# Router selection, second norm and phase stage of a language-model tower: digits spread over the feed-forward loop, a turn that centres, and a grid sum on ScalarE

### What is the reference?

```python
h = tok(x)                                    # embedding, causal conv, projection
h = h + rnn(layernorm(h))                     # two layers, 64 x 128 chunks, 256 hidden
z = layernorm(h)                              # input of the selected feed-forward
w = z @ wr + br                               # router weight of each token
idx = top_k(w, 512)[:, :511]                  # 511 tokens of each sequence
y = gelu(z @ w1 + b1) @ w2 + b2               # only used where selected
h = h + z + (y * w  at idx, 0 elsewhere)      # "processed + x", and the residual
z = layernorm(h)
kp = tanh(gelu(z@Wk1+bk1)@Wk2+bk2) * freq*pi  # and the same for the queries
V = z @ Wv + bv
h = h + z + norm(real(sum(cumsum(exp(i kp) V) * exp(-i qp)))) @ Wo + bo
h = h + moe(layernorm(h))                     # 8 experts, top 2
```

### Which lines change?

- Search: the weights are laid out by eight matmuls with a 0/1 matrix (`candidate`) in place of the two trips through DRAM. The digit matmuls use bf16, each digit takes fewer VectorE instructions, and the eight digits are placed between the matmuls of the first five sequences. The place of a token among equal ones and the number above the threshold are summed in one PSUM tile by TensorE (`count_places`), and one comparison follows.
- Feed-forward: one GELU for both halves (1,024 columns). The turn of its result is a matmul with `cmat`, which subtracts the mean over the 64 features and adds their sum as a 65th column. ScalarE moves it out of PSUM, not VectorE; the router weight is multiplied in with the selection.
- Residual: `res` has a 65th column with the sum that was taken off, and holds centred rows after each norm, so that the second norm has no mean and no subtraction. The third stage adds the mean back (`mean_back`).
- Phase loop: the second norm of the first sequences is worked on inside the feed-forward loop. For each sequence both hidden halves and the values come before the second matmuls, in PSUM banks of their own. The loops of ScalarE, VectorE and TensorE are unrolled. For the first half of a sequence VectorE rounds with two instructions as before; for the second half ScalarE adds the grid constant (`s_grid`), and VectorE has one instruction.
- The gelu table is loaded ahead of the last turns of the recurrence. GpSimd prepares the bf16 and 0/1 matrices ahead of the recurrence.

```diff
-        res = sb("res", [P, NT, D])
-        yw = sb("yw", [P, NT, D])
+        res = sb("res", [P, NT, D + 1])
         wr = sb("wr", [P, NT])
...
         halves_one = sb("halves_one", [P, 2])
         order = sb("order", [P, NE, NE])
...
+        cmat = sb("cmat", [P, 2 * (D + 1)])
+        candidate = sb("candidate", [NT, TT, B, P // B])
+        groupb, trixb = sb("groupb", [P, P], BF16), sb("trixb", [P, P], BF16)
...
-        def mean_of(dve, link, r):
-            link(dve.reduce_sum(r.stat[:, 0, :], r.cur[:, :, :], AX.X))
-        def centre(dve, r, g):
-            dve.scalar_tensor_tensor(r.xc[:, :, :], r.each(0), -1.0 / D, r.cur[:, :, :], ALU.mult,
-                                     ALU.add).then_inc(g.centred, 1)
+        def mean_of(dve, link, r, total):
+            link(dve.reduce_sum(total, r.cur[:, :, :], AX.X))
+        def centre(dve, r, g, total):
+            dve.scalar_tensor_tensor(r.xc[:, :, :], total.unsqueeze(2).to_broadcast([P, r.n, D]), -1.0 / D,
+                                     r.cur[:, :, :], ALU.mult, ALU.add).then_inc(g.centred, 1)
...
                 dve.wait_ge(done.normal, m + 1)
-                dve.tensor_tensor(own, r.cur[:, :, :], r.nrm[:, :, :], ALU.add)
+                dve.tensor_tensor(own, r.xc[:, :, :], r.nrm[:, :, :], ALU.add)
...
-            sp.wait_ge(s_wtc, 1)
-            sp.dma_start(router_dram.rearrange("b (t p) -> (b t) p", p=P), wt[0:NT, :]).then_inc(s_wdram, 16)
-            sp.wait_ge(s_wdram, 16)
-            for b in range(B):
-                sp.dma_start(wall[b * 16:b * 16 + 16, :],
-                             router_dram[b:b + 1, :].partition_broadcast(16)).then_inc(s_wall, 16)
...
+            link(pool.tensor_copy(groupb[:, :], group[:, :]))
+            link(pool.tensor_copy(trixb[:, :], trix[:, :]))
+            for t in range(TT):
+                link(pool.tensor_copy(candidate[:, t, :, :], eye[0:NT, t:NT:TT].unsqueeze(2).to_broadcast([NT, B, P // B])))
             recurrence(pool, lambda e, g: rec_pool(e, link, g))
             for i, r in enumerate(halves_of):
                 root(pool, link, r, done, SUBS + i)
             pool.wait_ge(done.copied, SUBS + 2)
+            pool.memset(nrmw[:, :, D:D + 1], 0.0).then_inc(s_fcb, 1)
             pool.memset(cp[:, :, :], 0.0).then_inc(s_fcb, 1)
...
+            def second_rstd(b):
+                pool.wait_ge(s_var, b + 1)
+                link(pool.tensor_scalar(stat[:, 3, :], stat[:, 2, :], EPS, None, ALU.add))
+                pool.tensor_tensor(stat[:, 4, :], stat[:, 3, :], nhalf[:, :], ALU.pow).then_inc(s_rstd, 1)
+            for b in range(B):
+                second_rstd(b)
...
-            halves_scalar(act, done, SUBS, xt_by[:, :, T - UNIT:T], (bank[2], bank[3]), SUBS, lambda: None)
+            table(ACT.Gelu_apprx_tanh)
             act.wait_ge(s_prep, 4)
             unscale = {i: load_scale(i) for i in (S_FF1, S_KQ1, S_V, S_E1)}
             act.wait_ge(s_w[6], 16 * len(loads[6]))
-            table(ACT.Gelu_apprx_tanh)
+            halves_scalar(act, done, SUBS, xt_by[:, :, T - UNIT:T], (bank[2], bank[3]), SUBS, lambda: None)
             act.wait_ge(s_wt, 1)
             act.activation(wt[0:NT, :], bank[6][0:NT, P:2 * P], ACT.Copy).then_inc(s_wtc, 1)
...
+            def ff_gelu(b, m):
+                act.wait_ge(s_ff, 2 * b + m + 1)
+                if b >= 2:
+                    act.wait_ge(s_y, b - 1)
+                act.activation((gel, gp)[b % 2][:, :, m, :], banks[m][:, :].rearrange("p (h t) -> p h t", h=2),
+                               ACT.Gelu_apprx_tanh, bias=column(FF_B1 + m), scale=unscale[S_FF1]).then_inc(s_g, 1)
+            def ff_sum(b):
+                act.wait_ge(s_y, b + 1)
+                if b:
+                    act.wait_ge(s_yt, b)
                 act.activation(yt[:, :], bank[4][:, :], ACT.Identity, bias=column(FF_B2)).then_inc(s_yc, 1)
...
+            def ff_kept(b):
+                act.wait_ge(s_yt, b + 1)
+                act.activation(yw[:, b * TT:(b + 1) * TT, :].rearrange("p (h i) d -> p i h d", h=2), turned_sums,
+                               ACT.Copy).then_inc(s_ytr, 1)
+            def second_square(b):
+                act.wait_ge(s_xc, b + 1)
+                if b:
+                    act.wait_ge(s_var, b)
+                act.activation(sq[:, :, :], xc2[:, b % 2, :, 0:D], ACT.Square, scale=D ** -0.5).then_inc(s_sq, 1)
+            def second_high(b):
+                norm_high(act, b, b)
+            def second_copy(b):
+                norm_copy(act, xt[:, b * T:(b + 1) * T], bank[5], b)
+            def phase_gelu(b):
+                for half in range(2):
+                    act.wait_ge(s_kq, b * 2 + half + 1)
+                    if b:
+                        act.wait_ge(s_ph, b * 2 + half - 1)
+                    act.activation(gel[:, half, 0, :], bank[half][:, :], ACT.Gelu, bias=column(KQ_B1),
+                                   scale=unscale[S_KQ1]).then_inc(s_kqg, 1)
+            def phase_values(b):
+                act.wait_ge(s_v, b + 1)
+                act.activation(vv[:, span(b), :], tokens(bank[4][:, :]), ACT.Identity,
+                               scale=unscale[S_V]).then_inc(s_vr, 1)
+            def phase_tanh(b):
+                for half in range(2):
+                    act.wait_ge(s_ph, b * 2 + half + 1)
+                    if b:
+                        act.wait_ge(s_thr_r, b)
+                    act.activation(th[:, half, :], bank[2 + half][:, :], ACT.Tanh, bias=column(KQ_B2)).then_inc(s_th, 1)
+                act.wait_ge(s_th, 2 * b + 2)
+                act.activation(whole[:, 1, :], th[:, 1, :], ACT.Identity, bias=column(GRID)).then_inc(s_grid, 1)
+            ff_gelu(0, 0)
+            ff_gelu(0, 1)
+            for b in range(B - 2):
+                ff_gelu(b + 1, 0)
+                ff_sum(b)
+                ff_gelu(b + 1, 1)
+                ff_kept(b)
+            second_square(0)
+            ff_gelu(B - 1, 0)
+            second_square(1)
+            ff_sum(B - 2)
+            second_high(0)
+            ff_gelu(B - 1, 1)
+            ff_kept(B - 2)
+            ff_sum(B - 1)
+            second_square(2)
+            second_copy(0)
+            ff_kept(B - 1)
+            second_high(1)
             table(ACT.Gelu)
...
+            for b in range(B):
+                if 1 < b < B - 1:
+                    second_square(b + 1)
+                if b:
+                    phase_gelu(b - 1)
+                    if b > 1:
+                        second_high(b)
+                    phase_values(b - 1)
+                    phase_tanh(b - 1)
+                    second_copy(b)
+            phase_gelu(B - 1)
+            phase_values(B - 1)
+            phase_tanh(B - 1)
             table(ACT.Sin)
...
+            def ff_hidden(b, m):
+                if b:
+                    pe.wait_ge(s_g, 2 * b + m - 1)
+                for half in range(2):
+                    mm = on_norm(banks[m][:, half * 512:half * 512 + 512], W_FF1 + m * P, P, b, half)
+                mm.then_inc(s_ff, 1)
+            def ff_second(b, m):
+                if b and m == 0:
+                    pe.wait_ge(s_yc, b)
+                pe.wait_ge(s_g, 2 * b + m + 1)
+                for half in range(2):
+                    mm = pe.matmul(bank[4][half * D:(half + 1) * D, :], ffw2[:, m, :], (gel, gp)[b % 2][:, half, m, :],
+                                   start=(m == 0), stop=(m == KH - 1), skip_group_check=True)
+                if m == KH - 1:
+                    mm.then_inc(s_y, 1)
+            def ff_turned(b):
+                pe.wait_ge(s_yc, b + 1)
+                if b:
+                    pe.wait_ge(s_ytr, b)
+                else:
+                    pe.wait_ge(s_kept, 1)
                 for i in range(4):
...
+                    mm = pe.matmul(banks[3][:, i * 256:i * 256 + 2 * (D + 1)], yt[:, i * P:(i + 1) * P], cmat[:, :],
+                                   start=True, stop=True, skip_group_check=True)
                 mm.then_inc(s_yt, 1)
...
             def count_digit(i):
                 pe.wait_ge(s_enough, i + 1)
...
+                pe.matmul(bank[5][:, 0:1], groupb[:, :], enough, start=True, stop=True,
+                          skip_group_check=True).then_inc(s_digit, 1)
+            def spread_threshold():
+                pe.wait_ge(s_thr, 1)
+                pe.matmul(bank[5][:, 8:8 + B], ones32[:, :], thr8, start=True, stop=True,
+                          skip_group_check=True).then_inc(s_thr_all, 1)
+            def count_places():
+                own = bank[5][:, 128:192].rearrange("p (b t) -> p b t", t=TT)
+                pe.wait_ge(s_above, 1)
+                pe.matmul(bank[5][:, 128:192], trixb[:, :], equal, start=True, stop=False, skip_group_check=True)
+                for s in range(1, TT):
+                    pe.matmul(own[:, :, s:TT], ones[:, :], by_seq(equal)[:, :, 0:TT - s], start=False, stop=False,
+                              skip_group_check=True)
```

(196 more changed lines are left out.)

242 lines of the change are left out of this document (46 added, 196 removed).

### What does the profiler show before the change?

One profiled execution on the slowest core, in us unless ns is written; L12 is line 12 of the kernel. 1 busy time (PEld: TensorE's weight loads), 2 busy tenths in 40 slices (PEclk: granted clock), 3 DMA queues, 4 the chain that ended last, 5 costly groups with the idle time before them and its releaser, 6 DMA issues.

```text
span 1269.6 us, 63563 instructions
## 1 busy us (share of the span) xinstructions
PE 1165.8 (92%) x27015; PEld 957.8 (75%) x27015; DVE 724.8 (57%) x3291; ACT 812.8 (64%) x4662; POOL 127.9 (10%) x217
## 2 busy tenths in 40 slices
PE   3799999999999999999999999969367799899998
PEld 2699999999999999999999999963223488333332
DVE  7555455555555555555555444444678466778774
ACT  1466677777777777777777766647255777465654
POOL 4200000000000000000000000010011023111010
PEclk9555555555555555555555555559666799899999
DMA  4000000000000000000000000000000000000000
GB/s 136 8 8 9 13 9 9 9 12 9 8 13 9 9 9 13 9 9 8 5 5 4 5 4 4 5 2 19 0 1 0 1 1 2 1 9 17 10 18 17
DMA packets 20898, 13.87 MB, mean 11 GB/s; under 512 B 11202, under 2 KB 19915, under 8 KB 20620
## 3 DMA queue, kind: packets, MB, share of 16 engines
q1 hardware_dynamic: 20620, 9.88, 2.9%
HBM read 7.74 MB, written 2.13 MB: 8 GB/s over the span
## 4 chain that ended last, share of the span: by engine, by line
PE 78%; issue 12%; DVE 5%; ACT 3%; POOL 2%; SPq 0%; DMA 0%; POOLq 0%; DVEq 0%; ACTq 0%
PE bank L663 41%; PE bank L759 7%; PE bank L1556 4%; PE bank L742 4%; PE bank L1336 4%; PE bank L445 4%; PE bank L538 3%; PE bank L1541 2%; PE bank L737 2%; PE bank L1450 1%; PE bank L754 1%; PE bank L399 1%; DVE gp L1938 1%; PE bank L462 1%; ACT space L1162 1%
## 5 line engine op out<-in xcount | busy, mean ns | idle before, releaser
L663 PE MATMUL bank<-space,whh_hi 128*128 128x8 f16 x16384 | 611.9, 169 | 11.2 <-DVE space L790 4.9
L663 PEld LDWEIGHTS bank<-space,whh_hi 128*128 128x128 f16 x16384 | 530.4, 105 | 34.4 <-DVE space L790 9.0
L790 DVE TENSOR_TENSOR space<-h_f,space 128x16 f16<-128x16 f32 x2048 | 288.8, 175 | 397.4 <-ACT h_f L771 392.4
L771 ACT ACTIVATE h_f<-bank 128x16 f32<-128x16 f32 x2048 | 299.2, 183 | 244.8 <-PE bank L663 237.3
L777 ACT ACTIVATE space<-bank 128x16 f16<-128x16 f32 x2048 | 298.0, 183 | 1.3 <-PE bank L663 1.3
L759 PE MATMUL bank<-space,wih_hi 128*128 128x32 f16 x2048 | 178.3, 188 | 0.0
L663 PE MATMUL bank<-space,whh_lo 128*128 128x32 f16 (+1 forms) x2096 | 145.2, 190 | 0.0
L742 PE MATMUL bank<-xr,wih_lo 128*128 128x32 f16 x512 | 123.3, 241 | 0.0
L1216 ACT ACTIVATE gel<-bank,ebias 128x512 f32<-128x512 f32 x128 | 81.0, 684 | 58.3 <-PE bank L1336 58.3
L445 PE MATMUL bank<-onehot,tab 128*128 128x128 f16 x448 | 116.8, 266 | 0.0
L759 PEld LDWEIGHTS bank<-space,wih_hi 128*128 128x128 f16 x2048 | 114.2, 104 | 0.2 <-issue 0.2
(11 more groups left out here) (286 smaller groups left out, 1631.3 us busy)
## 6 DMA issues: line engine op xcount, KB each, us to landing
space<-in_x SPq DMA_DIRECT2D x28, 129.0 KB, 3.2
out<-res SPq DMA_DIRECT2D x8, 256.0 KB, 2.6
space<-in_wrec SPq DMA_DIRECT2D x1, 768.0 KB, 4.1
space<-in_wx SPq DMA_DIRECT2D x1, 740.5 KB, 9.1
space<-router_dram SPq DMA_DIRECT2D x8, 64.0 KB, 2.4
brec<-in_brec SPq DMA_DIRECT2D x1, 260.0 KB
ew<-in_ew SPq DMA_DIRECT2D x1, 256.0 KB, 3.8
sel<-in_sel SPq DMA_DIRECT2D x1, 256.0 KB, 3.6
```

Source lines behind the costliest of these rows:

```text
L663: mm = pe.matmul(own[:, m, :], w[:, k, m * P:(m + 1) * P], steps(h, k), start=False, stop=False, skip_group_check=True)
L771: act.activation(h_f[layer][:, s % 2, :, :], own, ACT.Tanh, scale=scale[layer]).then_inc(s_h[layer], 1)
L790: dve.tensor_tensor(h[layer][:, :, s % RINGS[layer], 1, :], h_f[layer][:, s % 2, :, :], h[layer][:, :, s % RINGS[layer], 0, :], ALU.subtra ...
```

### How fast was the old version?

| | us |
|---|---|
| median of three runs | 1269.85 (1269.3 to 1270.29) |
| profiled execution, its own time | 1271.37 |
| its span | 1269.6 |
| mean granted TensorE clock | 0.634 of full |
| PE busy | 1165.8 |
| DVE busy | 724.8 |
| ACT busy | 812.8 |
| POOL busy | 127.9 |

### What did the forecast say?

With the recurrence, two thirds of the span, unchanged, the hole before the phase loop and that loop's TensorE cycle set the time. Terms -15 + 2 - 7.5 - 4 + 1.5 = -23 gave 1247 us, range 1231 to 1255.

### Faster or slower?

| | before | after |
|---|---|---|
| median us (lowest to highest) | 1269.78 (1269.3 to 1270.29) | 1239.05 (1236.77 to 1239.82) |
| span of the profiled execution | 1269.6 | 1235.0 |
| mean granted TensorE clock | 0.634 | 0.646 |

What follows compares the result with a forecast made beforehand.

Steps and rivals of the forecast that it cites:

- The hole: Between feed-forward loop and phase loop: of 11.5 us without any matmul about 5 us should remain, minus 15 us.
- The start of the feed-forward, plus 2 us: Start of the feed-forward loop: layout matmuls and the wait for the first digit cost about 2 us.
- The phase loop, minus 7.5 us and minus 4 for a higher clock: Phase loop: cycle from 10.05 to 9.1 us, eight cycles give 7.5 us; a clock above 0.67 gives 4 more.
- the next bound: Phase loop: if a higher clock shrinks the matmuls, ScalarE, about 6.7 us for a sequence, becomes the bound.
- The strongest counter-argument: Unrolled programs and eight GpSimd copies delay recurrence or experts, clock falls to 0.5: about 1273 us; no chance given.
- The likeliest case of the forecast: Whole kernel: the summed terms give minus 23 us, so 1247 us.
- The grid sum on ScalarE: Phase loop: the grid sum now stands before the copy and takes about 0.69 us of each 9.1 us cycle.
- The ends: After the phase loop: adding the means back costs plus 1 us, the grid sum at the end 0.5 us.

### Why was the prediction right in direction and within its range, and wrong in its parts?

The forecast was 1247 us with a range of 1231 to 1255; the kernel takes 1239.05 us, 30.7 us less than before, where 23 had been forecast. The main cause is the phase loop: in the two traces it shrank from 80.4 to 54.6 us, a cycle (one sequence in this loop) of 10.3 us becoming one of 6.95, and with the loop's old arrangement put back (each half's second matmul right behind its hidden one, the norm's mean computed, no norm begun ahead) the kernel took 1262.8 us, 23.8 of the 30.7 us, with nearly the old cycle (10.2 us) and the old clock (0.66). The second cause is the hole in front of it, 21.9 us before and 0.3 after, of which 12.8 us were given back in longer stretches elsewhere.

**The hole.** The forecast said that of the hole between feed-forward and phase loop about 5 us would remain, a gain of 15 us. It vanished, 21.6 us: the first turn (the transposition of a normed sequence) lies inside the feed-forward, and ScalarE's last parts run beside TensorE. The direction was right, the remainder was not there. With a wait of 16.2 us put in front of the loop the kernel took 15.0 us more, in one execution, and the loop behind it only 0.7 us more in its trace, so such a hole costs about its length and little behind it.

**The start of the feed-forward, plus 2 us.** This term stood for the layout of the router weights by matmuls and the wait for the first digit of the threshold's search, and it was mis-sized: the feed-forward stretch grew by 8.9 us. 4.0 us are these two (9.0 us from the first hidden matmul to the first second matmul, 5.0 before). The 16 layout records alone take 3.8 us, as they fall in the time in which the clock is still at 1.2 GHz behind the recurrence (granted 0.50 from 861.8 to 869.0 us); 16 fp32 records of 128 columns take 1.95 us later in the same trace at 2.4 GHz. About 3 us are the turns: four matmuls with the centring matrix take 1.14 us where four transpositions took 0.64, and TensorE is busy without a break there, so seven sequences at 4.8 in place of 4.4 us pay it. The rest, about 2 us, holds the first norm's turn (0.6 us), the ranking's matmuls (0.5 us) and short waits in the last two sequences. The Trainium skill ("Perfetto Trace Analysis", Transposes) says to do a logical transposition as a transposition and not as an ordinary matmul. The trace agrees in the price, 1.14 against 0.64 us, though the matmul here also centres and sums; the forecast left this term out.

**The phase loop, minus 7.5 us and minus 4 for a higher clock.** This is the step that failed most: 25.8 us. The forecast took TensorE's 6.5 us at a clock of 0.67 as a fixed block of the cycle, added the tanh, the grid sum and the copy and came to 9.1 us. The chain was the right one: TensorE does wait in each cycle for tanh, grid sum and copy, 2.00 us. But the block is not fixed. The same matmuls took 7.3 us before at a mean clock of 0.66, 5.6 us in about half of the cycles after (0.78) and 3.95 us in the others (1.0). In the slower cycles the clock falls to 1.2 GHz as the wait of 2.00 us ends and is back 3.4 us later. Waits alone do not settle when it falls. With waits of 2.00 us in front of each sequence the cycles alternate between 7.6 and 5.95 us, and in another execution, with only GpSimd's copies moved, two cycles of 7.6 us follow each other. With waits of 1.2 and 0.95 us all cycles are at 1.0. With the old order, waits that add up to 2.6 to 2.9 us go with 7.4 us at 1.0 as well as with 9.9 us at 0.66, and in the whole old loop, with 2.9 us, all cycles measured have 0.66 or 0.67. With the mean computed again the waits add up to 3.1 us in a cycle of 7.4 us, and three such cycles in a row stay at 1.0. What tips the clock stays open. The Trainium skill ("TensorE: Matmul & The Clock Gate", "HAM oscillation — how this bites in real kernels") tells of a kernel in which a wait puts TensorE back to the lower clock in every turn of its loop. The trace agrees that this happens in a real loop, here in every second cycle (0.78 and 1.00 alternately).

ScalarE's 6.7 us for a sequence, which the forecast named as the next bound, were too much: its rows gave 5.4 us a cycle, 6.1 with the grid sum, and 5.7 to 6.0 us were measured. The cycles at 2.4 GHz take 5.95 us, with ScalarE busy 5.67 of them, so it is indeed close to being the bound there.

Three things shorten the cycle, and they overlap. Taking away one alone: without working ahead (the norm begun one sequence early, the rounding two late) the kernel took 1257.1 us, 18.0 us more, as VectorE then waits for the square and for GpSimd's pow within the cycle, which takes 9.4 us whatever the clock; with the matmuls and ScalarE's functions in the old order it took 1253.0 us, 13.9 us more; with the norm's mean computed again 1241.2 us, 2.1 us more, about the size of the spread. Put back one after the other (the old order, the mean, no working ahead) they make 13.9, 2.7 and 7.1 us. So the centred residual and its 65th column, which take 1.6 us a sequence off VectorE, are worth little in this loop; the arrangement is worth nearly all.

**The strongest counter-argument.** It named extra GpSimd copies that hold up the recurrence, and they did so, if not to the 1273 us that it gave: the pow on which the recurrence waits moved from 37.76 to 41.40 us, and the recurrence ended 3.65 us later. With the copies made inside the recurrence the pow is at 37.95 us, and the kernel took 1234.2 us, 4.9 us less (executions from 1231.9 to 1238.3). In the trace of the slowest of these the recurrence ended only 1.9 us earlier, so how much of the delay can be had back is known only roughly. The likeliest case of the forecast had no term for it, though the trace before showed GpSimd at work up to that pow.

**The grid sum on ScalarE.** The forecast counted it as 0.7 us in each cycle, inside a loop that was to gain. As a part by itself it is a loss: with both halves rounded on VectorE the kernel took 1231.1 us, 8 us less by the medians. It stands between the tanh and the copy for which TensorE waits; without it that wait is 1.2 us, the clock stays at 1.0, and VectorE, busy 29.1 of 30.2 us, becomes the bound.

**The ends.** Plus 1.5 us was forecast for the means added back and the last grid sum; the last two stretches show 0.8 us.

The errors cancelled in part, and that was luck: the hole and the loop gave 20.9 us more in the traces than forecast (47.4 against 26.5), and the feed-forward and the start took 10 us more (12.0 against 2). Without those 10 us the time would have been about 1229 us (an estimate, 1239 less 10), below the stated range.

### What carries over to other kernels?

When a loop hands work around between four engines, size it by the chain of handovers and ask at which TensorE clock its matmuls will run: here the same matmuls took from 3.95 to 7.3 us of a cycle, and a rearrangement that shortened the waits gained on both, though no rule for the clock came out of these runs. Work that one engine can begin a sequence ahead (here a square, a sum and a pow) was worth more, 18.0 us, than instructions removed from an engine with slack, 2.1 us. Work added where TensorE still runs at 1.2 GHz is dear: the 16 layout matmul records took 3.8 us there, where 16 of like size took 1.95 us at 2.4 GHz. Before work is moved to a less busy engine, look at what stands behind it there: 0.7 us of ScalarE in front of a copy cost about 8 us over the loop, and 3.6 us of GpSimd in front of one pow delayed the start of the recurrence by as much.

### What did the runs show of the hardware?

- TensorE's granted clock came back quickly: after a wait of 16.2 us the next three cycles had means of 0.69, 0.78 and 1.00, and from the second on the pattern was that of the kernel without the wait.
- A loop can hold a steady mixed clock: before (but for its first cycles), and in the rebuilt old loop, each cycle of 10 us had 0.66 or 0.67 with TensorE busy 7.3 us; the same matmuls at 1.0 need 3.95 to 4.6 us. Busy time that grows with the lower clock hides how little work there is.
- Removing 0.7 us from the chain in each cycle shortened seven cycles by 5.9 us in the traces and the kernel by 8 us in the medians. The cycles at the lower clock went away with it, and VectorE became the bound in most of the others.
- The sum of the waits does not decide the clock: with 2.00 us a cycle three of seven cycles had 0.78, and with 2.9 to 3.1 us in three pieces three cycles in a row had 1.00.
